# A POOL memset behind every fourth indirect transfer in two stages of a graph network kernel

## The chip, the cores and the metric

The kernel runs on one core of a Trainium2 chip. The metric is the device time of one execution in microseconds: the median of three timed runs. Engines are named as in the profile: PE (TensorE), DVE (VectorE), ACT (ScalarE), POOL (GpSimd) and SP (SyncE, which only issues DMAs here). A difference of about 0.5% is what the measurement can tell from none.

## The reference

There are 100000 nodes with 64 features and 25000 edges `(src, dst)`, sorted by `dst`. Two graph layers follow each other, each with a layer norm and a residual:

```python
edge_index = jnp.stack([src, dst])
h = jnp.maximum(_layernorm(x, axis=-1), 0.0)
x = x + _L0_gnn_ref(h, edge_index, edge_attr_3, edge_weight, ...)
h = jnp.maximum(_layernorm(x, axis=-1), 0.0)
x = x + _L1_gnn_ref(h, ..., src, dst)
```

Layer 0 is an attention over edges with four heads, two sets of logits and a softmax within each receiver. Layer 1 runs three rounds on the result. With `row = src` and `col = dst`, each round is:

```python
f1 = jax.nn.relu(x[row] @ nb_W[l] + nb_b[l])
f2 = jax.nn.relu(x[col] @ self_W[l] + self_b[l])
h = jax.nn.relu(jnp.concatenate([f1, f2], axis=1) @ att1_W[l] + att1_b[l])
log_alpha = (h @ att2_W[l] + att2_b[l])[:, 0]
mask = jnp.clip(jax.nn.sigmoid(log_alpha) * (ZETA - GAMMA) + GAMMA, 0.0, 1.0)
rowsum = jax.ops.segment_sum(mask, row, num_segments=n) + 1e-06
d_inv_sqrt = jnp.clip(rowsum ** (-0.5), 0.0, 10.0)
vals = mask * d_inv_sqrt[row] * d_inv_sqrt[col]
x = jax.ops.segment_sum(vals[:, None] * x[col], row, num_segments=n)
out = out + x
```

So each round needs, for every edge, the features of both ends, and the degree factor of the far end.

## The kernel before

The edges lie in tiles of 128, one edge a partition, and the tiles go four at a time as a chunk (`C = 4`). Layer 0 has 50 chunks, layer 1 has 49 (`NC1`, 196 tiles). The order of work is written out by hand: each engine has one list of instructions, and semaphores tie the lists together.

POOL issues all gathers and scatters as indirect DMAs of 128 rows each, one for each tile. In order: 400 fetches of node rows for layer 0 (L1999, L2008), 64 fetches of ids (L2023), 200 scatters of layer 0's rows (L682), 392 fetches for layer 1 (L1088), then the part that the change touches, in `L1_pool`:

- the **degree fetch** of round 0: for 19 of the 49 chunks (`BROUGHT`), `bring_degrees` (L1076) issues four transfers of one number a row; the other 30 chunks get their factors by a lookup with matmuls. Between these fetches POOL clears the parts of `far` that have been used (L1099, memsets of 128x256, after `z_done` of ScalarE);
- the **far row stage** of round 1: `ahead` (L1108) issues 4 x 49 transfers that bring the far ends' rows of `x` from DRAM into `far`. It waits for the table of stored rows (signal `table` of SP, L1186), and then only for its own landings, five chunks back (`RING = 5`). All 49 chunks of `far` fit, so POOL waits for no consumer;
- the degree fetch of round 1, 19 chunks without clears between them, and then the far row stage of round 2;
- after round 2's aggregation starts, 196 scatters of the output (L1115).

In a far row stage the consumers run as a staged list over the 49 chunks. PE transposes a chunk that has landed (`turn`, L1526), multiplies (`m1`, L1536 and L1537; `m2`, L1544 and L1545; `m3`, L1550), and ScalarE copies or activates each result (L1436, L1441 and L1442, L1449). ScalarE also has the square and the root of a dense layer norm (L412, L417) in the same list, whose other parts are VectorE's (`run_step`, L384 to L403, from L396 to L396 one step), which stream the node rows to the output; SP loads and stores them. In its first 25 steps VectorE also makes two scans of the own rows (L1250). The stage ends with the sigmoid (L1453), read by L1321.

Between two far row stages lies `aggregate_dve`: over 49 chunks, VectorE selects or multiplies the degree factors (L1385, L1391), ScalarE weighs the rows (L1479, signal `z_done`), PE transposes them (L1585), VectorE scans (L1398), PE turns them back (L1600), ScalarE copies them (L1462) and SP stores them.

`den` is a work area of 128x4800 fp32. Its columns from 4288 on are used in layer 0, and by nothing in layer 1.

Of the kernel before, what the change touches and what calls it, by code (L numbers as in the profile page):

```python
# [46 lines left out]
NC1 = T1 // C  # L47
# [22 lines left out]
BROUGHT = [c for c in range(1, T1 // C) if c % 5 in (0, 3)]  # L70
# [21 lines left out]
def build(nc, a, out):  # L92
    ctx = ExitStack()
    with ctx:
        def sb(name, shape, dt=F32):
            return ctx.enter_context(nc.sbuf_tensor(name, shape, dt))

        def sem(name):
            return ctx.enter_context(nc.semaphore(name))
# [27 lines left out]
        den = sb("den", [P, 9 * RW * F + 192])  # L127
# [124 lines left out]
        MR, PF, PB_, MT, DEGR = [den[0:RB1, 2560 + k * 256:2816 + k * 256] for k in range(5)]  # L252
        B1, B2, CARF, CARB = [den[0:1, 3840 + k * 100:3840 + k * 100 + RB1] for k in range(4)]
        X2 = den[0:1, 4240:4242]
        SUM = [G[:, b, 0:2].rearrange("p c d f -> p (c d) f") for b in range(2)]
        link, linkR, full, A1, A2r = [sb(n_, [1, RB1]) for n_ in ("link", "linkR", "full", "both_full", "both_fullR")]
        CR2 = sb("CR2", [1, 2])
# [38 lines left out]
        def signal(name):  # L296

            if name not in s:
                s[name] = sem(name)
            return s[name]  # L300

        def staged(n, stages):

            for i in range(n + max(lag for lag, _ in stages)):
                for lag, fn in stages:
                    if 0 <= i - lag < n:
                        fn(i - lag)
# [10 lines left out]
        def by_pair(t_):  # L318
            return t_.rearrange("p (q h) f -> p q h f", h=2)

        def by_half(t_):
            return t_.rearrange("p (h q) f -> p q h f", h=2)
# [711 lines left out]
        def ring_need(use, i):  # L1034
            k = i % RING
            return rows_in(k) + (16 * C) * ((use - 1) * len(range(k, NC1, RING)) + i // RING + 1)

        def ahead(g, use, order, issue):

            for i, c in enumerate(order):  # L1040
                landed = signal(f"ring{i % RING}")
                if i >= RING:
                    g.wait_ge(landed, ring_need(use, i - RING))
                for u in range(C * c, C * c + C):
                    issue(u).then_inc(landed, 16)

        FORWARD, REVERSED = list(range(NC1)), list(range(NC1))[::-1]

# [18 lines left out]
        def brought_need(l, i):  # L1067
            k = i % 4
            return 16 * C * (len(range(k, NCH, 4)) + l * len(range(k, len(BROUGHT), 4)) + i // 4 + 1)

        def bring_degrees(g, l, i, top):
            landed = signal(f"n_out{i % 4}")
            if i >= 4:
                g.wait_ge(landed, brought_need(l, i - 4))
            for u in range(C * BROUGHT[i], C * BROUGHT[i] + C):
                g.indirect_dma_start(DCc[:, u:u + 1], None, degree_d, bass.IndirectOffsetOnAxis(ap=pos_i[:, u:u + 1], axis=0),  # L1076
                                     bounds_check=top, oob_is_err=False).then_inc(landed, 16)

        def L1_pool(g, top):

# [12 lines left out]
            for i in range(len(BROUGHT) + 1):  # L1093
                if i < len(BROUGHT):
                    bring_degrees(g, 0, i, top)
                upto = max(0, BROUGHT[i] - 3) if i < len(BROUGHT) else NC1
                for c in range(cleared, upto):
                    g.wait_ge(signal("z_done"), c + 1)
                    g.memset(far[:, C * c:C * c + C, :], 0.0)  # L1099
                cleared = upto  # L1100
            g.drain()
            for l in range(1, LAYERS):
                if l == 2:
                    g.wait_ge(signal("degrees_out"), 64)
                    for i in range(len(BROUGHT)):
                        bring_degrees(g, 1, i, top)
                g.wait_ge(signal("table"), l)
                ahead(g, l, REVERSED, lambda u, l=l: g.indirect_dma_start(  # L1108
                    far[:, tile_of(u // C, u % C), :], None, xt_d[l - 1], bass.IndirectOffsetOnAxis(ap=pos_i[:, u:u + 1], axis=0), bounds_check=top, oob_is_err=False))
            for c in range(NC1):  # L1110
                b = c % 2
                g.wait_ge(signal("q2_fin"), c + 1)
                for k in range(C):
                    u = tile_of(c, k)
                    g.indirect_dma_start(out, bass.IndirectOffsetOnAxis(ap=scat_i[1][:, u:u + 1], axis=0), SUM[b][:, k, :], None,  # L1115
                                         bounds_check=top, oob_is_err=False).then_inc(signal(f"f_out{b}"), 16)
# [6 lines left out]
        def tile_of(c, grp):  # L1123
            return C * c + 2 * (grp % 2) + grp // 2
# [193 lines left out]
        def rowsum_dve(v, l):  # L1318
# [20 lines left out]
            v.drain()  # L1339
            v.tensor_tensor(X2, CARF[:, 48::49], full[:, 48::49], ALU.mult)  # L1340
            v.drain()
            v.tensor_tensor(X2, X2, last[:, 48::49], ALU.add)
            v.drain()
            v.tensor_tensor(B2[:, 48::49], X2[:, ::-1], CR2[:, :], ALU.mult)
            v.drain()
# [30 lines left out]
        def aggregate_dve(v, l):  # L1376
# [28 lines left out]
            def final(c):  # L1405
# [4 lines left out]
                if c >= 2:  # L1410
                    v.wait_ge(signal(f"f_out{b}"), 16 * C * (c // 2))
                v.tensor_tensor(SUM[b], bank[6 + b][:, 0:256].rearrange("p (k f) -> p k f", f=F), LR[d][0], ALU.add)
                v.drain()
                v.tensor_tensor(by_pair(SUM[b]), by_pair(SUM[b]), by_half(LR[d][1]), ALU.add).then_inc(signal("q2_fin"), 1)  # L1414
            staged(NC1, [(0, select), (2, scan)] + ([(3, final)] if l == 2 else []))
# [639 lines left out]
```

## Time and profile before

| what | us |
|---|---|
| median of three timed runs | 2740.86 |
| lowest and highest of them | 2736.95, 2749.91 |
| the profiled execution: its span, from the first to the last instruction | 3537.5 |
| POOL busy in it | 1878.2 (53%) |
| DVE busy | 1980.5 (56%) |
| PE busy | 1671.9 (47%) |
| ACT busy | 1197.4 (34%) |

The profiled execution has no other time than its span. It is longer than the timed runs, so its durations are not those of a timed run one by one; the stretches of it are still read for what each engine does and waits for. In the waits, "issue" means that nothing in the profile released the instruction, and "remote", as "another core or an unknown queue" in the chain, that a signal came whose producer had ended long before or isn't known.

### The profile page before, as it was taken

How to read it: one execution, taken by the hardware profiler on the slowest of the kernel's cores; microseconds unless marked ns; L12 is line 12 of the kernel's file. 1: busy time of each engine (PE TensorE's matmuls, PEld its weight loads, DVE VectorE, ACT ScalarE, POOL GpSimd, SP SyncE). 2: the span in 40 equal slices, each digit the busy share in tenths (PEclk: the TensorE clock that was granted, in tenths of full speed). 3: DMA queues.
4: the chain of work that ended last, by engine and by line, in shares of the span. 5: the costliest groups of instructions: out<-in, count | busy, mean ns of one | idle time of the engine just before them, and what ended most of it. 6: DMA issues, size and time to landing. Idle time of an engine off the chain costs nothing.

```text
span 3537.5 us, 33522 instructions
## 1 busy us (share of the span) xinstructions
PE 1671.9 (47%) x8938; PEld 1263.7 (36%) x8938; DVE 1980.5 (56%) x5467; ACT 1197.4 (34%) x2834; POOL 1878.2 (53%) x1863
## 2 busy tenths in 40 slices
PE   1146665662677724445444652126516311565553
PEld 0145554551455423333333431014405200353332
DVE  6757787888666534444443662128707411687554
ACT  0045554551344312222223651014518200354432
POOL 0076776767556566556565657740170677003665
PEclk9977778775788856666766775559858555797655
DMA  0034443440111131111211231013203200233442
GB/s 6 13 87 114 124 115 114 115 115 25 37 45 52 43 81 47 46 47 50 51 35 30 65 87 27 21 33 113 91 8 86 60 24 24 72 123 97 106 102 73
DMA packets 280383, 230.52 MB, mean 65 GB/s; under 512 B 158166, under 2 KB 210316, under 8 KB 280069
## 3 DMA queue, kind: packets, MB, share of 16 engines
q1 hardware_dynamic: 222725, 188.32, 18.8%
q0 software_dynamic: 57472, 40.06, 5.3%
q8 instruction: 75, 1.23, 0.1%
q14 instruction: 111, 0.91, 0.1%
HBM read 155.70 MB, written 84.44 MB: 68 GB/s over the span
## 4 chain that ended last, share of the span: by engine, by line
DVE 31%; another core or an unknown queue 27%; issue 13%; PE 10%; ACT 8%; DVEq 7%; DMA 2%; POOL 2%; SPq 1%; ACTq 1%
PE bank L1575 3%; DVE den L403 2%; DVE den L399 2%; DVE XC L587 2%; DVE dstat L391 2%; DVE regs L403 1%; DVE G L401 1%; DVE XC L577 1%; DVE G L386 1%; DVE den L1385 1%; DVE big L1719 1%; DVEq L385 1%; DVE stat L575 1%; ACT den L1479 1%
## 5 line engine op out<-in xcount | busy, mean ns | idle before, releaser
L1108 POOL DMA_INDIRECT big<-layer_rows,late x392 | 396.2, 1011 | 234.7 <-issue 118.7
L1115 POOL DMA_INDIRECT out<-G,scat_i x196 | 193.7, 988 | 318.8 <-DVE G L1414 260.5
L1999 POOL DMA_INDIRECT regs<-in_x,G x200 | 214.7, 1074 | 230.9 <-DVEq L1851 170.3
L1088 POOL DMA_INDIRECT G<-x_after_layer,own_i x196 | 199.0, 1015 | 190.2 <-DVE VS L1225 132.9
L1076 POOL DMA_INDIRECT late<-degree_factors,late x152 | 152.0, 1000 | 272.9 <-DMA degree_factors<-den 229.7
L2008 POOL DMA_INDIRECT regs<-in_x,G x200 | 220.8, 1104 | 136.8 <-DVE G L542 82.6
L682 POOL DMA_INDIRECT x_after_layer<-big,scat_i x200 | 196.9, 985 | 157.1 <-DVE big L851 101.1
L396 DVE RECIPROCAL bank<-dstat 128x8 f32<-128x8 f32 (+1 forms) x98 | 20.0, 204 | 431.7 <-issue 358.0
L1575 PE MATMUL bank<-regs,SQ 99*128 99x256 bf16 x1308 | 232.0, 349 | 58.5 <-issue 37.5
L1536 PE MATMUL bank<-big,regs 128*128 128x256 f32 x294 | 129.2, 531 | 261.7 <-issue 142.7
L1088 POOL DMA_INDIRECT G<-x_after_layer,far_i x196 | 198.1, 1011 | 62.6 <-issue 62.6
L1385 DVE SCALAR_TENSOR_TENSOR den<-steps,late,bank 128x256 f32<-128x256 f32 x436 | 182.3, 474 | 75.6 <-remote 41.2
L1575 PEld LDWEIGHTS bank<-regs,SQ 99*128 99x128 bf16 x1308 | 157.5, 124 | 117.9 <-issue 46.3
L1479 ACT ACTIVATE den<-big,VAL 128x64 f32<-128x64 f32 x588 | 154.8, 334 | 129.4 <-remote 88.7
L1600 PE MATMUL bank<-ident,big 128*128 128x128 f32 x294 | 78.6, 360 | 246.4 <-ACT TS L1462 127.8
L1398 DVE TENSOR_TENSOR_SCAN big<-regs,big,bank 128x256 f32<-128x256 bf16 x144 | 107.5, 747 | 151.8 <-remote 94.7
L1544 PE MATMUL bank<-den,regs 128*128 128x256 f32 x294 | 118.5, 493 | 130.0 <-issue 109.2
L441 PE MATMUL bank<-regs 128*128 128x128 f32 x784 | 132.3, 320 | 90.6 <-DVE den L399 69.9
L1267 DVE SCALAR_TENSOR_TENSOR regs<-bank,late,steps 128x256 f32<-128x256 f32 x196 | 84.1, 479 | 146.0 <-remote 139.9
L1536 PEld LDWEIGHTS bank<-big,regs 128*128 128x128 f32 x294 | 59.5, 251 | 285.7 <-issue 148.5
L1550 PE MATMUL bank<-den,regs 128*98 128x256 f32 x294 | 102.3, 433 | 122.0 <-issue 109.7
L1522 PE MATMUL bank<-ident,XC 128*128 128x128 f32 x196 | 48.0, 392 | 228.8 <-DVEq L1226 154.8
(425 smaller groups left out, 5305.4 us busy)
## 6 DMA issues: line engine op xcount, KB each, us to landing
den<-in_x SPq DMA_DIRECT2D x96, 256.0 KB
x_after_layer<-den SPq DMA_DIRECT2D x96, 256.0 KB
regs<-x_after_layer SPq DMA_DIRECT2D x96, 256.0 KB
out<-regs SPq DMA_DIRECT2D x96, 256.0 KB
XC<-row_of_far_degree SPq DMA_DIRECT2D x109, 128.0 KB
layer_rows<-TS SPq DMA_DIRECT2D x98, 128.0 KB
regs<-row_of_edge SPq DMA_DIRECT2D x83, 128.0 KB
regs<-sought SPq DMA_DIRECT2D x49, 196.0 KB
```

What stands on the lines that cost most here:

```text
L441: ins = pe.matmul(bank[(3, 6)[d % 2]][:, q * P:(q + 1) * P], XT[d % 2][:, q * P:(q + 1) * P], CM, start=True, stop=True)
L682: g.indirect_dma_start(x1_d, bass.IndirectOffsetOnAxis(ap=scat_i[0][:, u:u + 1], axis=0), big2[:, u, :], None, bounds_check=top, oob_is_er ...
L1076: g.indirect_dma_start(DCc[:, u:u + 1], None, degree_d, bass.IndirectOffsetOnAxis(ap=pos_i[:, u:u + 1], axis=0), bounds_check=top, oob_is_ ...
L1088: g.indirect_dma_start(G[:, b, grp // 2, grp % 2, :], None, x1_d, bass.IndirectOffsetOnAxis(ap=ix[:, u:u + 1], axis=0), bounds_check=top, ...
L1108: ahead(g, l, REVERSED, lambda u, l=l: g.indirect_dma_start(far[:, tile_of(u // C, u % C), :], None, xt_d[l - 1], bass.IndirectOffsetOnAxi ...
L1115: g.indirect_dma_start(out, bass.IndirectOffsetOnAxis(ap=scat_i[1][:, u:u + 1], axis=0), SUM[b][:, k, :], None, bounds_check=top, oob_is_e ...
L1385: v.scalar_tensor_tensor(PICK[k], steps[:, :], far_c[:, u:u + 1], bank[2 + 2 * (j % 2) + k // 2][:, (k % 2) * 256:(k % 2) * 256 + 256], AL ...
L1479: ins = s_.activation(Z[b][:, k, :], far[:, C * c + k, :], ACT.Copy, scale=VAL1[:, C * c + t:C * c + t + 1])
L1536: pe.matmul(bank[2 + b][:, 0:256], wb[:, 0, l, :], ownT[:, 256 * c:256 * c + 256], start=True, stop=True)
L1575: ins = pe.matmul(bank[2 + 2 * b + k // 2][:, (k % 2) * 256:(k % 2) * 256 + 256], OH[b][0:RB1 + 1, k * P:(k + 1) * P], TAB[0:RB1 + 1, part ...
L1999: g.indirect_dma_start(GR[:, c % DEEP, k, 0, :], None, a["x"], bass.IndirectOffsetOnAxis(ap=own0[:, c * C + k:c * C + k + 1], axis=0), bou ...
L2008: g.indirect_dma_start(GR[:, c % DEEP, k, 1, :], None, a["x"], bass.IndirectOffsetOnAxis(ap=far0[:, c * C + k:c * C + k + 1], axis=0), bou ...
```

## The change

After each group of four indirect transfers, in `ahead` (both far row stages) and in `bring_degrees` (both degree fetches), POOL sets a block of 128x512 fp32 in `den` to zero. Nothing reads the block. Each memset waits for the count of those before it and adds one to the same semaphore; the count is worked out from the place in the order (19 degree groups, 49 far groups, 19, 49).

```diff
         X2 = den[0:1, 4240:4242]
+        PACE = den[:, 4288:4800]
...
                 for u in range(C * c, C * c + C):
                     issue(u).then_inc(landed, 16)
+                clear_scratch(g, len(BROUGHT) * use + NC1 * (use - 1) + i)
...
             for u in range(C * BROUGHT[i], C * BROUGHT[i] + C):
                 g.indirect_dma_start(DCc[:, u:u + 1], None, degree_d, bass.IndirectOffsetOnAxis(ap=pos_i[:, u:u + 1], axis=0),
                                      bounds_check=top, oob_is_err=False).then_inc(landed, 16)
+            clear_scratch(g, (len(BROUGHT) + NC1) * l + i)
+
+        def clear_scratch(g, before):
+            if before:
+                g.wait_ge(signal("scratch_clear"), before)
+            g.memset(PACE, 0.0).then_inc(signal("scratch_clear"), 1)
```

## Rows read from the trace of the kernel before

**Rows 1.** The page's head and its chain of waits, by engine.
```profile
span 3537.5 us, 33522 instructions
...
DVE 31%; another core or an unknown queue 27%; issue 13%; PE 10%; ACT 8%; DVEq 7%; DMA 2%; POOL 2%; SPq 1%; ACTq 1%
```

**Rows 2.** Waits of ScalarE: who waited for whom, us in total, times, longest.
```profile
ACT den L1441 <- remote: 175.9, 30, 10.1
```

**Rows 3.** Timelines: start us, us, instruction, in brackets the idle time before it.
```profile
2112.73 0.66 PE L1526 MATMUL bank<-ident,big 128*128 128x128 f32 x2 [3.31 <-DMA big<-layer_rows,late]
...
2113.43 0.38 ACT L1436 ACTIVATE den<-bank 128x256 f32<-128x256 f32 x1 [2.43 <-PE bank L1526]
...
2207.82 0.64 PE L1526 MATMUL bank<-ident,big 128*128 128x128 f32 x2
...
2218.23 0.38 ACT L1436 ACTIVATE den<-bank 128x256 f32<-128x256 f32 x1 [10.72 <-issue]
...
2343.05 1.50 POOL L1108 DMA_INDIRECT big<-layer_rows,late  x1 [0.30 <-issue]
...
2352.80 1.00 POOL L1108 DMA_INDIRECT big<-layer_rows,late  x1 [0.30 <-issue]
...
2354.08 1.06 PE L1537 MATMUL bank<-den,regs 128*128 128x256 f32 x2
2361.73 0.47 ACT L1441 ACTIVATE den<-bank,bias 128x256 f32<-128x256 f32 x1 [8.72 <-remote]
...
2622.49 1.06 ACT L1479 ACTIVATE den<-big,VAL 128x64 f32<-128x64 f32 x4 [38.14 <-remote]
```

**Rows 4.** Stretches: length, then PE, PEld, DVE, ACT, POOL busy, clock, DMA share, GB/s.
```profile
1950.00:2095.00 145.00, 91.72 (x557) 71.06 (x555) 91.23 (x341) 101.04 (x301) 90.60 (x125) 0.78 0.33 70
2095.00:2357.00 262.00, 56.65 (x132) 33.62 (x132) 58.22 (x93) 25.68 (x64) 198.99 (x196) 0.52 0.12 33
2357.00:2539.00 182.00, 113.61 (x456) 85.80 (x456) 146.41 (x249) 88.51 (x233) 0.00 (x0) 0.90 0.33 103
...
2555.00:2660.00 105.00, 15.41 (x82) 10.78 (x80) 12.12 (x51) 14.05 (x38) 74.13 (x75) 0.53 0.05 9
2660.00:2760.00 100.00, 65.00 (x466) 52.27 (x466) 79.26 (x290) 85.93 (x264) 0.18 (x1) 0.88 0.41 90
2760.00:3020.00 260.00, 54.93 (x124) 32.26 (x124) 53.29 (x85) 24.11 (x60) 196.99 (x196) 0.51 0.12 31
```

**Rows 5.** POOL's groups by line: busy us, mean ns of one, idle before and its releasers.
```profile
L1108 POOL DMA_INDIRECT big<-layer_rows,late x392 | 396.2, 1011 | 234.7 <-issue 118.7 <-SPq L1186 115.9
...
L1076 POOL DMA_INDIRECT late<-degree_factors,late x152 | 152.0, 1000 | 272.9 <-DMA degree_factors<-den 229.7 <-issue 43.2
...
L1099 POOL MEMSET big<- 128x256 f32 x49 | 14.6, 326 | 26.3 <-ACT den L1479 26.3
```

**Rows 6.** Timeline of POOL in the degree fetch of round 0, around a pair of clears.
```profile
1989.15 1.00 POOL L1076 DMA_INDIRECT late<-degree_factors,late  x1 [0.30 <-issue]
1990.15 0.58 POOL L1099 MEMSET big<- 128x256 f32 x2
1990.89 1.01 POOL L1076 DMA_INDIRECT late<-degree_factors,late  x1 [0.16 <-issue]
```

**Rows 7.** Timeline of VectorE's dense steps after POOL's stage, with scans and without.
```profile
2396.37 0.18 DVE L396 RECIPROCAL bank<-dstat 128x8 f32<-128x8 f32 x1
...
2401.65 0.18 DVE L396 RECIPROCAL bank<-dstat 128x8 f32<-128x8 f32 x1
...
2499.51 0.21 DVE L396 RECIPROCAL bank<-dstat 128x8 f32<-128x8 f32 x1 [0.37 <-ACT dstat L417]
...
2503.59 0.21 DVE L396 RECIPROCAL bank<-dstat 128x8 f32<-128x8 f32 x1 [0.37 <-ACT dstat L417]
```

**Rows 8.** Timeline of VectorE at the ends of the two far row stages.
```profile
2539.00 0.29 DVE L1321 TENSOR_SCALAR den<-den 98x256 f32<-98x256 f32 x1 [2.47 <-ACT den L1453]
...
3205.10 0.29 DVE L1321 TENSOR_SCALAR den<-den 98x256 f32<-98x256 f32 x1 [2.12 <-ACT den L1453]
```

## The prediction

> **What bounds the kernel now.** I began with the page's head and its chain of waits [rows 1]. The profiled execution took 3537.5 us, its span, and no other time is given around it; the median of the timed runs is 2740.86 us, 796.6 us (23%) less. The chain gives 27% of the span, some 955 us, to "another core or an unknown queue". On one core there is no other core: the waiting instruction was released by a signal whose producer had long finished. So the profiled execution holds more unexplained waiting than its whole excess over the timed runs. That decides how the rest has to be read.
>
> The waits of ScalarE say whose signals are late [rows 2]: its largest, for the matmul result m1 (175.9 us in 30 waits), is marked "remote", the name this view has for such a release. The timelines of the first far row stage shows it directly [rows 3]: at 2112 us the transpose L1526 ends at 2113.39 (2112.73 plus 0.66) and ScalarE's L1436 starts at 2113.43; at 2207 us the same transpose ends at 2208.46 and L1436 starts at 2218.23, 9.8 us late. The lateness outlives its surroundings: POOL's last transfer of the stage ends at 2353.80, m1 at 2355.14, and L1441 still starts only at 2361.73.
>
> The table of stretches shows what that costs in the profile [rows 4]. While POOL issues its 196 transfers (2095 to 2357, again 2760 to 3020), PE runs only 132 and 124 matmul instructions, and 456 follow after the first of these stretches, once POOL has finished. In the degree fetch of round 1 (2555 to 2660) PE runs 82, and one wait of ScalarE lasts 38.14 us [rows 3]. The same work in round 0 (1950 to 2095), where POOL already mixes clears into its fetches, takes 145 us; round 1 takes 205 (two rows). So in the **profile**, unbroken transfers go with late PE signals, and clears between them with nearly prompt ones.
>
> What POOL itself does is simpler [rows 5]. A far row transfer takes 1.011 us, and the idle time ahead of it is 118.7 us over 390, or 0.30: 1.31 us each, 5.26 a chunk of four, 258 us a stage, as the stretch of 262 us says. Its waits are "issue" and, twice, the table of stored rows (SPq L1186). No consumer holds it, as the whole destination fits.
>
> **The change, part by part.** It adds 136 memsets of 128x512 on POOL: 49 in each of two far row stages, 19 in each of two degree fetches. Each first waits for the previous memset, four transfers earlier, which has always ended: that wait is free. Queued behind a memset are only POOL's next transfers; nobody reads the block, so nobody else waits for the memset's signal. No DMA is added, and nothing is moved past SP's queue.
>
> Cost of one. No memset of 512 columns stands in the trace. The nearest row is the pair of 128x256 clears of round 0, the same columns in all, which lasts 0.58 us [rows 6]; one alone has a mean of 326 ns [rows 5]. The transfer behind the pair starts 1.74 us after the one ahead (1990.89 less 1989.15), against 1.30 without it: the pair fills the gap that stands there anyway, and the price is **0.44 us**. The Trainium skill, Perfetto Trace Analysis, section GPSIMD Engine Instruction, says to time GpSimd by start-to-start spacing, not by reported spans; by spans the 98 memsets of the far stages would be 58 us, by spacing 43. I take the spacing, which the rows show. Bounds: below, nothing, where the clear is hidden; above, 0.44 plus the 0.5 us by which the slowest transfer of the stage (1.50 us, [rows 3]) exceeds the usual one, 0.94 us, if VectorE's work can hold a memset as it may have held that transfer. The 49 clears of the trace took their 326 ns beside a VectorE that was busy for 91 of 145 us [rows 4, 5], so I stay at 0.44.
>
> Far row stages. With prompt signals, what ends last? POOL's 258 us, or VectorE's dense step: 5.28 us a step with two scans (2396.37 to 2401.65), 25 times, and 4.07 without (2499.51 to 2503.59), 24 times [rows 7]: 132 + 98 = 230 us. POOL is the longer by 28 us and its last rows are needed by the last matmuls, so its 49 x 0.44 = 21.6 us land on the path: **2 x 21.6 = 43 us**. In the first half VectorE's 5.28 already covers 0.02 us a chunk, under 1 us.
>
> Degree fetches. Round 0 waits for z_done, with 26.3 us of idle time ahead of the clears [rows 5], which covers 19 x 0.44 = 8.4 us. Round 1 issues 76 transfers, 99 us, beside an aggregation that would take about 145 as in round 0 [rows 4]; then POOL waits for the table (115.9 us in the two rounds, [rows 5]). A chunk is fetched each 5.2 us and needed each 145/19 = 7.6; 5.7 still holds. I count 0, and 17 at most if these covers shrink in the timed runs.
>
> Sum for the timed runs: 43 us, so 2740.86 + 43 = **2784 us**. The sum rests on the assumption that the timed runs have prompt signals and POOL at about its profiled pace. In the profile I expect another sign: if 0.44 us of pause lets PE's signals through as in round 0, the far stages fall from 444 and 445 us (from the start of the stretches at 2095 and 2760 to the reader of the sigmoid at 2539.0 and 3205.1, [rows 4, 8]) to 49 x 5.70 + 12 = 291, and round 1's aggregation from 205 to 145: 153 + 154 + 60 = 367 us less profiled span, near 3170, while the timed median rises.
>
> **The rivals.** *Faster: the late signals are in the timed runs too.* For it: they stand in 27% of the chain, and a clear every fourth transfer copies the pattern of round 0, which is quicker by 60 us. Against it: at most 955 - 797 = 158 us of 955 can be left once the excess is taken off, a share of 17%, if lateness is the excess. With share s the change gives 2740.86 + 43 - s x (367 + 43): it breaks even at s = 0.105 and at 0.25 gives 2681 us. The mechanism is PE's signal in the far stages, the price 153 us a stage at s = 1. The Trainium skill, Runtime: NRT & Kernel Launch, section on the preamble/postamble breakdown, has a fixed gap of about 6.2 us between a profile's total and the reported time; by it the timed runs would carry all the waits and s would be near 1, with a time near 2375. Here the gap is 797 us, so the trace disagrees. I give this rival 0.18.
>
> *Hidden: POOL is quicker in the timed runs and VectorE ends last.* The 0.30 us ahead of each transfer may be the profiler's as well. VectorE's 230 us plus 8 to drain equal POOL's 196 transfers plus 12 at 1.15 us each; below that part of the clear is free, and at 1.04 (196 x 1.04 + 21.6 + 12 = 238) all of it. For it: the median leaves room, and the excess need not be waits alone. Against it: 1.30 is the same in tight and loose stretches. Time: about 2746 with the degrees' small share. Chance 0.19.
>
> *Dearer: VectorE holds the memsets.* At 0.94 us each the far stages pay 92 us, and the degree fetches come out of cover for up to 17: 2833 to 2850. The clears of round 0 speak against it, though VectorE reads more from its own memory in the far stages. Chance 0.08.
>
> *The clears do nothing for the signals,* in the profile. That changes the trace but not the sum, as I expect none of the lateness in the timed runs; it is no case of its own.
>
> **How the numbers follow.** The forecast has 0.55: 2784, on its own from 2765 to 2805 (0.2 us a memset either way). Hidden 0.19 reaches down to about 2738; dearer 0.08 starts at the top. Below lies the faster case with 0.18. The range from 2725 to 2825 takes in forecast, hidden, the lower part of dearer and the small gains of the faster case, and leaves out some 0.18. About 0.5%, 14 us, is what a measurement of this kernel can tell from no change. Faster takes the faster rival's 0.18; within 0.5% takes hidden's, with a little from the forecast's low end and less what of hidden costs over 14 us, 0.19; slower 0.63.
>
> **What would show it.** In the changed kernel's profile: memsets of about 0.58 us; transfers around them 1.74 us apart instead of 1.30; POOL's far stretches near 280 us instead of 258. Then PE's matmul count inside these stretches says whether signals became prompt: above 450 of some 590 if so, about 130 if not. A profiled span that falls by hundreds of us beside a timed median that rises would show that the waits belong to the profiled execution. A timed median under 2727 us would make the reading of the gap wrong, and with it the forecast; one within 14 us would say that POOL's pace did not end these stages; one above 2825 that the memsets are not the 0.44 us of round 0.

## The result and the profile after

The changed kernel takes 2794.4 us, the median of four runs (2791.54 to 2797.68); the kernel before, in the four runs beside them, 2742.19. The ratio is 1.0191, with a 95% interval from 1.0170 to 1.0211: slower by 52 us, where 43 were forecast.

The head of the changed kernel's page and its chain by engine:

```profile
span 2795.9 us, 33658 instructions
...
POOL 56%; issue 19%; DVE 9%; PE 6%; DVEq 3%; ACT 2%; DMA 2%; SPq 1%; ACTq 0%; POOLq 0%
```

Beside [rows 1] two things have changed. The 27% of "another core or an unknown queue" are gone, and the profiled execution now has about the length of the other runs: its own time was 2797.68 us, 1.8 more than its span. The span fell by 741.6 us while the time rose by 52. So the trace of before can't be set against this one stage by stage. The first experiment therefore profiled the kernel before once more, unchanged. The head and the chain of that execution:

```profile
span 2751.1 us, 33522 instructions
...
POOL 51%; issue 19%; DVE 10%; PE 8%; DVEq 4%; ACT 4%; DMA 3%; SPq 1%; ACTq 0%; POOLq 0%
```

No late signals here either, and no clear in the code. This second execution is what the changed kernel is compared with from here on.

Stretches from POOL's first fetch of a stage to its first of the next, or to the reader of the sigmoid. The columns are those of [rows 4]: length, then PE, PEld, DVE, ACT and POOL busy, granted clock, DMA share, GB/s. In order: degree fetch of round 0, far stage of round 1, degree fetch of round 1, far stage of round 2; the last two rows are the parts of the far stages up to the end of POOL's last transfer. The kernel before, second execution:

```profile
1667.90:1789.80 121.90, 82.73 (x556) 64.97 (x554) 91.01 (x341) 99.53 (x301) 89.75 (x126) 0.84 0.39 84
1789.80:2059.90 270.10, 162.68 (x588) 119.45 (x588) 204.01 (x341) 123.06 (x296) 201.24 (x196) 0.83 0.34 101
2073.50:2190.60 117.10, 74.17 (x558) 59.54 (x556) 91.16 (x342) 99.42 (x301) 75.85 (x76) 0.92 0.45 87
2190.60:2459.10 268.50, 164.44 (x588) 120.31 (x588) 203.94 (x341) 122.73 (x296) 199.63 (x196) 0.82 0.34 100
...
1789.80:2050.60 260.80, 155.72 (x558) 114.33 (x558) 200.24 (x334) 116.58 (x283) 201.24 (x196) 0.82 0.35 103
2190.60:2449.70 259.10, 157.17 (x557) 115.04 (x558) 200.16 (x334) 116.12 (x282) 199.60 (x196) 0.81 0.35 103
```

The changed kernel, the same six stretches:

```profile
1659.20:1786.40 127.20, 84.08 (x556) 65.40 (x553) 91.50 (x341) 100.29 (x301) 98.41 (x145) 0.84 0.38 80
1786.40:2078.00 291.60, 171.79 (x588) 126.50 (x588) 205.04 (x341) 120.36 (x297) 230.08 (x245) 0.79 0.31 94
2091.90:2209.70 117.80, 78.19 (x558) 62.98 (x556) 91.24 (x342) 99.67 (x301) 86.16 (x96) 0.88 0.39 87
2209.70:2504.00 294.30, 174.54 (x588) 127.78 (x588) 205.10 (x341) 120.87 (x296) 230.76 (x245) 0.78 0.31 92
...
1786.40:2068.70 282.30, 165.09 (x558) 121.37 (x558) 202.15 (x336) 114.92 (x285) 229.56 (x245) 0.78 0.32 95
2209.70:2492.70 283.00, 166.15 (x558) 121.56 (x558) 200.28 (x333) 114.55 (x283) 230.27 (x245) 0.77 0.31 94
```

The lengths of the first four rows, set against each other, answer the question where the time went: 5.3 + 21.5 + 0.7 + 25.8 = 53.3 us, of which 47.3 lie in the far stages. Nothing else in these rounds moved: from the first reader of the sigmoid to the third are 805.3 us (1653.8 to 2459.1) and 858.9 (1645.1 to 2504.0), 53.6 more. The spans differ by 44.8 only, as all that runs ahead of the first reader, which the change leaves as it was, took 8.7 us less in this execution of the changed kernel. One execution is not exact to the microsecond: the degree fetches that hold no added clear took 120.4 to 122.2 us in round 0 and 114.7 to 120.9 in round 1, over the executions of the kernel before and of the variants below that show no late signals. So 5.3 is clear of that spread and 0.7 is not.

POOL's groups in the changed kernel, to set beside [rows 5]:

```profile
L1116 POOL DMA_INDIRECT big<-layer_rows,late x392 | 408.1, 1041 | 124.4 <-issue 113.1 <-SPq L1194 11.3
...
L1085 POOL MEMSET den<- 128x512 f32 x136 | 73.9, 543 | 0.0
L1107 POOL MEMSET big<- 128x256 f32 x49 | 13.7, 329 | 0.8 <-ACT den L1487 0.8
```

And in the second execution of the kernel before:

```profile
L1108 POOL DMA_INDIRECT big<-layer_rows,late x392 | 400.9, 1023 | 145.1 <-issue 118.9 <-SPq L1186 26.2
...
L1099 POOL MEMSET big<- 128x256 f32 x49 | 13.9, 329 | 3.9 <-ACT den L1479 3.8
```

Three terms to read: the memset lasts 543 ns and never waits (idle 0.0); a far transfer is 18 ns longer in the mean, while its median stays at 1.00 us, so a few long ones were added and not a little to each; and POOL's slack, which [rows 5] gave as 115.9 us before the table and 26.3 before its own clears, was only 26.2 and 3.9 in a run without late signals.

POOL's timeline in the changed kernel: inside the first far stage, at the end of the degree fetch of round 0, and at the end of that of round 1.

```profile
1899.68 1.00 POOL L1116 DMA_INDIRECT big<-layer_rows,late  x1 [0.30 <-issue]
1900.67 0.54 POOL L1085 MEMSET den<- 128x512 f32 x1
1901.38 1.00 POOL L1116 DMA_INDIRECT big<-layer_rows,late  x1 [0.17 <-issue]
...
1775.63 0.54 POOL L1085 MEMSET den<- 128x512 f32 x1
1776.09 1.59 POOL L1107 MEMSET big<- 128x256 f32 x6
1778.43 0.31 POOL L1107 MEMSET big<- 128x256 f32 x1 [0.75 <-ACT den L1487]
1786.39 1.00 POOL L1116 DMA_INDIRECT big<-layer_rows,late  x1 [7.64 <-issue]
...
2197.85 0.54 POOL L1085 MEMSET den<- 128x512 f32 x1
2209.67 1.00 POOL L1116 DMA_INDIRECT big<-layer_rows,late  x1 [11.28 <-SPq L1194]
```

The first three rows are the price: 1.70 us from transfer to transfer against 1.30. The memset starts as the transfer ends, and the next transfer follows it by 0.17 us instead of 0.30: 0.54 + 0.17 - 0.30 = 0.41. So 48 of them (the 49th stands behind the stage's last transfer) are 20 us, and 196 transfers longer by 18 ns in the mean are 3.5: 23 together, where the far stages grew by 21.5 and 25.8. In the degree fetch of round 0, 18 of the 19 clears stand ahead of POOL's own clears and not ahead of a transfer; there one costs 0.46 (1775.63 to 1776.09). The last two rows are the end of round 1's degree fetch. The clears delay it, and the table still comes 11.28 us later. In the kernel before, the waits for the table were 7.83 us in round 0 and 18.39 in round 1:

```profile
1789.79 1.00 POOL L1108 DMA_INDIRECT big<-layer_rows,late  x1 [7.83 <-SPq L1186]
...
2171.24 1.00 POOL L1076 DMA_INDIRECT late<-degree_factors,late  x1 [0.30 <-issue]
2190.62 1.00 POOL L1108 DMA_INDIRECT big<-layer_rows,late  x1 [18.39 <-SPq L1186]
```

In round 1 the wait took up most of the delay. It is not all of it cover, though: the table is stored from rows that need the fetched factors. In round 0 POOL waits for the table as long as before (7.64 us, 7.83 before), and yet the stretch is 5.3 us longer.

What ends a far stage is seen in the chain of work followed back from its end. Round 1, the kernel before in its second execution (1789.8 to 2059.9 us), and the changed kernel (1786.4 to 2078.0):

```profile
by line: POOL big L1108 74.1%; issue 22.1%; DMA big<-layer_rows,late 0.9%; PE bank L1545 0.5%; PE bank L1544 0.5%; ACT L1453 0.5%; PE bank L1536 0.3%; PE bank L1537 0.3%; PE bank L1550 0.3%; ACT den L1453 0.2%; ACT den L1449 0.2%; PE bank L
...
by line: POOL big L1116 69.5%; issue 18.2%; POOL den L1085 8.9%; DMA big<-layer_rows,late 0.8%; PE bank L1553 0.4%; PE bank L1552 0.4%; ACT L1461 0.4%; PE bank L1544 0.3%; PE bank L1545 0.3%; PE bank L1558 0.3%; ACT den L1461 0.2%; ACT den
```

POOL's transfers with the gaps ahead of them hold 96% of it before; with the clears (L1085) they hold 97% after. That VectorE is not what ends these stages is also seen in its waits, in us, times, and the longest. In the second execution of the kernel before:

```profile
DVE bank L396 <- ACT dstat L417: 80.9, 57, 3.8
...
DVE VAL L1391 <- DMA late<-degree_factors,late: 6.3, 5, 2.1
```

In the changed kernel:

```profile
DVE bank L397 <- ACT dstat L418: 125.5, 74, 4.2
...
DVE VAL L1399 <- DMA late<-degree_factors,late: 21.7, 20, 2.6
```

VectorE's dense steps wait 44.6 us more for ScalarE, whose list stands still while PE waits for rows: nearly all that the two far stages grew by is new idle time on VectorE. The second row of each is the degree fetch: VectorE now waits 20 times for a factor that POOL brings, where it waited 5 times.

### The profile page after: what moved, and what is told of

Read it like the earlier page. It is cut to its first block, busy times and chain, and to the rows that moved or that the text cites. A ratio compares the mean times of both kernels' runs of the same rounds, so it can differ in the third digit from the quotient of the medians.

```text
span 2795.9 us, 33658 instructions
## 1 busy us (share of the span) xinstructions
PE 1606.3 (57%) x8938; PEld 1261.2 (45%) x8938; DVE 1979.0 (71%) x5467; ACT 1220.1 (44%) x2834; POOL 1952.6 (70%) x1999
## 4 chain that ended last, share of the span: by engine, by line
POOL 56%; issue 19%; DVE 9%; PE 6%; DVEq 3%; ACT 2%; DMA 2%; SPq 1%; ACTq 0%; POOLq 0%
POOL big L1116 15%; POOL G L1096 13%; POOL regs L2016 7%; POOL regs L2007 7%; POOL out L1123 7%; POOL late L1078 4%; POOL den L1085 2%; PE bank L1007 2%; DVE big L1727 2%; DVEq L1726 1%; PE bank L1016 1%; PE bank L998 1%; PE bank L663 1%; DVE bank L838 1%; ACT regs L652 0%
## 5 line engine op out<-in xcount | busy, mean ns | idle before, releaser
L1116 POOL DMA_INDIRECT big<-layer_rows,late x392 | 408.1, 1041 | 124.4 <-issue 113.1
L2007 POOL DMA_INDIRECT regs<-in_x,G x200 | 202.6, 1013 | 231.0 <-DVEq L1859 170.4
L2016 POOL DMA_INDIRECT regs<-in_x,G x200 | 221.8, 1109 | 62.7 <-issue 60.3
L1534 PE MATMUL bank<-ident,big 128*128 128x128 f32 x196 | 51.9, 357 | 243.8 <-DMA big<-layer_rows,late 243.8
L593 ACT ACTIVATE SQ<-XC 128x512 f32<-128x512 f32 x99 | 62.3, 629 | 291.1 <-DVE XC L578 291.0
L442 PEld LDWEIGHTS bank<-regs 128*128 128x128 f32 x784 | 112.7, 221 | 130.8 <-issue 129.7
L1534 PEld LDWEIGHTS bank<-ident,big 128*128 128x128 f32 x196 | 24.0, 171 | 289.0 <-issue 288.8
L1444 ACT ACTIVATE den<-bank 128x256 f32<-128x256 f32 x147 | 56.1, 382 | 219.6 <-PE bank L1534 219.6
L530 PE MATMUL bank<-regs 128*128 128x196 bf16 x800 | 125.2, 300 | 26.4 <-DVE regs L546 23.2
L1477 ACT ACTIVATE SQ<-XC,row_of 128x512 bf16<-128x512 bf16 x109 | 78.0, 715 | 133.7 <-DMA XC<-row_of_far_degree 119.5
L1530 PEld LDWEIGHTS bank<-ident,XC 128*128 128x128 f32 x196 | 33.3, 207 | 222.8 <-issue 222.8
```

What stands on the lines that cost most here:

```text
L442: ins = pe.matmul(bank[(3, 6)[d % 2]][:, q * P:(q + 1) * P], XT[d % 2][:, q * P:(q + 1) * P], CM, start=True, stop=True)
L530: pe.matmul(o_, GE[b][h][:, k * P:(k + 1) * P], LT[:, h, part, :], start=(h + part == 0), stop=False)
L1116: ahead(g, l, REVERSED, lambda u, l=l: g.indirect_dma_start(far[:, tile_of(u // C, u % C), :], None, xt_d[l - 1], bass.IndirectOffsetOnAxi ...
L2007: g.indirect_dma_start(GR[:, c % DEEP, k, 0, :], None, a["x"], bass.IndirectOffsetOnAxis(ap=own0[:, c * C + k:c * C + k + 1], axis=0), bou ...
L2016: g.indirect_dma_start(GR[:, c % DEEP, k, 1, :], None, a["x"], bass.IndirectOffsetOnAxis(ap=far0[:, c * C + k:c * C + k + 1], axis=0), bou ...
```

## The experiments

**The kernel before, unchanged, profiled again.**

> The kernel before, unchanged, profiled once more. If the late PE signals belonged to that one profiled execution, the span is near the timed 2742 us and ScalarE's L1436 follows the transpose within 0.1 us in the far stages. If they belong to every profile of this program, and the clears removed them, the span is near 3500 us again, with some 130 PE matmul instructions inside a far stage.

2752.91 us with a span of 2751.1 (rows above); the other 17 runs of it in this group have a median of 2749.08. The stretch of round 1's far stage took 270.1 us instead of 444, and PE ran all 588 matmul instructions in it, without a clear. The lateness belonged to that one execution. A third profile of the kernel before was taken later:

> The kernel before once more, for a third profiled execution. If the late signals of the first are of single executions: a span near 2750, as in the second. If they come in a good share of profiled executions: a span of 3000 or more is as likely.

2744.66 us, span 2742.9, no late signals; and none of the 61 runs of the unchanged kernel beside these experiments took more than 2757.26 us. Nor had any of the nine profiles of the changed kernel and its variants: each span is within 4 us of the median of that kernel's runs.

**One place at a time.** In each variant the counts of the clears that are left are worked out anew. The clears in the far stages alone:

```diff
             for u in range(C * BROUGHT[i], C * BROUGHT[i] + C):
...
-            clear_scratch(g, (len(BROUGHT) + NC1) * l + i)
```

> Clears in the two far row stages alone, 98 of the 136. Theory 1 (POOL's spacing grows by 0.43 to 0.44 us a clear and POOL ends these stages): plus 42 to 43 us, near 2785 us. Theory 2 (each of the 136 clears costs the same 52/136 = 0.38 us wherever it stands): plus 37.6 us, near 2780 us. Theory 3 (VectorE covers the first half of a stage): plus 20 to 30 us.

2794.88 us (2788.02 to 2798.22), ratio 1.0161 [1.0134, 1.0187]: 2749.08 x 0.0161 = 44 us. And in the degree fetches alone:

```diff
                 for u in range(C * c, C * c + C):
                     issue(u).then_inc(landed, 16)
-                clear_scratch(g, len(BROUGHT) * use + NC1 * (use - 1) + i)
```

> Clears in the two degree fetches alone, 38 of the 136. Theory 1 (POOL paces a part of these stretches as well): plus 9 to 10 us, near 2751 us. Theory 2 (0.38 us each): plus 14.6 us, near 2757 us. If the fetches are hidden as the prediction's likeliest value had it: no change, 2742 us within 5.

2755.49 us (12 runs), ratio 1.0023 [1.0010, 1.0036]: 6 us, not 0. The two parts add up to 50 of the 52, which is the whole within their intervals. The 6 were then split by round, with `if l == 0:` or `if l == 1:` ahead of the clear in `bring_degrees`. Round 0:

> The 19 clears stand in the degree fetch of round 0 alone, where POOL's clears of used parts had only 3.9 us of idle time ahead of them in the second profiled execution of the kernel before. Theory 1 (that cover is too small, round 1's is not): about +5.5 us of the +6.4 that both fetches cost, ratio near 1.002. Theory 2 (the cost is shared evenly by the two fetches): +3.2. The recorded prediction: 0.

2754.52 us (12 runs) beside 2748.43, ratio 1.0026 [1.0014, 1.0037], or 7 us. POOL's clears of used parts in it, and VectorE's wait for the brought factors:

```profile
L1107 POOL MEMSET big<- 128x256 f32 x49 | 13.7, 329 | 0.9 <-ACT den L1487 0.9
...
DVE VAL L1399 <- DMA late<-degree_factors,late: 16.1, 17, 2.3
```

Round 1:

> The 19 clears stand in the degree fetch of round 1 alone, whose end waits for the table of stored rows. Theory 1: 0 to +1 us, ratio 1.000. Theory 2: +3.2 us. The recorded prediction: 0.

2746.16 us (12 runs), ratio 0.9993 [0.9981, 1.0005]: nothing, or 1.4 us at most. So the degree fetches' cost is round 0's. In the changed kernel the first of its 76 fetches and the last start 115.5 us apart, against 107.2 in the second execution of the kernel before. The stretch grew by 5.3 of these 8.3 us (127.2 against 121.9). The other 3 were taken up by what the aggregation lagged behind the fetches, as POOL's wait for `z_done` shows, which fell from 3.9 to 0.8. The chain of that stretch, followed back from its end, in the kernel before (second execution) and in the changed kernel:

```profile
by line: POOL late L1076 18.8%; PE bank L1575 15.8%; issue 14.1%; ACT den L1479 12.4%; DMA layer_rows<-TS 12.3%; ACT TS L1462 5.4%; PE bank L1600 4.9%; PE bank L1585 3.5%; DMA late<-degree_factors,late 3.1%; ACTq L1470 2.6%; ACT SQ L1469 2.
...
by line: POOL late L1078 55.7%; issue 16.9%; POOL big L1107 7.9%; POOL den L1085 7.2%; DMA layer_rows<-TS 2.9%; DVE den L1393 1.9%; DMA late<-degree_factors,late 1.8%; ACT den L1487 1.3%; DVE big L1406 1.2%; PE bank L1608 1.0%; ACT TS L1470
```

Before, the aggregation's own work ends the stretch, and the fetches hold a fifth of the chain (in the third execution a third, 31.9%). With the clears they hold more than half: they have become what the table waits for. In round 1, where POOL has no clears of used parts to make, the fetches start 97.7 us apart from first to last, and 104.9 with the added clears; both still lie within the aggregation's own 117. The chain shows how near that is to its end: the fetches of round 1 hold 46.6% of it in the changed kernel, and 3% or less before.

**The length of the clear.** With half the columns, `PACE = den[:, 4288:4544]`:

> The same 136 clears, of 256 columns. Theory 1: 0.33 us behind the transfer and 0.16 after, less the 0.30 gap, 0.19 us each: far stages 98 x 0.19 = 19 us, degree fetches 2 to 3: 2771 us. Theory 2 (cost by itself, little by length): plus 40 us or more, near 2790 us.

2771.8 us (4 runs), ratio 1.0075 [1.0058, 1.0092], or about 21 us. POOL around one of its clears:

```profile
1902.35 0.99 POOL L1116 DMA_INDIRECT big<-layer_rows,late  x1 [0.30 <-issue]
1903.34 0.34 POOL L1085 MEMSET den<- 128x256 f32 x1
1903.84 1.00 POOL L1116 DMA_INDIRECT big<-layer_rows,late  x1 [0.17 <-issue]
```

1.49 us, a price of 0.19. With one column, `PACE = den[:, 4288:4289]`, all 136 clears and their signals kept:

> The same 136 clears, of one column (128x1) instead of 512. Theory 1 (a clear costs what it is longer than the gap that stands behind a transfer anyway): a one-column memset took 0.1 us in the trace, transfer 1.00 plus 0.10 plus 0.16 is 1.26 us, under the usual 1.30, so no cost: 2749 us within 6, perhaps 5 less. Theory 2 (an added instruction with its wait and signal costs by itself, about 0.38 us of the 0.54): plus 35 to 50 us.

2748.26 us (11 runs) beside 2747.32 (21), ratio 0.9996 [0.9987, 1.0005]. The instruction, its wait and its signal cost nothing that these runs can tell; the columns are the cost. With two clears of 512 columns per group, the second waiting for the first:

```diff
+                for k in range(2):
+                    clear_scratch(g, 2 * (len(BROUGHT) * use + NC1 * (use - 1) + i) + k)
...
+            for k in range(2):
+                clear_scratch(g, 2 * ((len(BROUGHT) + NC1) * l + i) + k)
```

> Two clears behind each fourth transfer, the second waiting for the first. The second finds no gap to fill. Theory 1: it adds its whole 0.54 us and the wait for the first one's signal, 0.1 or so, in the far stages 98 x 0.6 = 59 us and in the degree fetches up to 38 x 0.6 = 23 more: 2855 to 2880 us. Theory 2 (0.38 us for any clear): plus 104 us over before, near 2846 us.

2875.78 us (4 runs), ratio 1.0466 [1.0437, 1.0494]. POOL around a pair and at the start of round 2's far stage, and VectorE's wait:

```profile
1904.68 1.00 POOL L1118 DMA_INDIRECT big<-layer_rows,late  x1 [0.30 <-issue]
1905.67 1.12 POOL L1087 MEMSET den<- 128x512 f32 x2
1906.95 1.00 POOL L1118 DMA_INDIRECT big<-layer_rows,late  x1 [0.16 <-issue]
...
2257.21 1.00 POOL L1118 DMA_INDIRECT big<-layer_rows,late  x1 [8.60 <-SPq L1196]
...
DVE bank L397 <- ACT dstat L418: 180.4, 91, 5.0
```

2.27 us, a price of 0.97 for the two: the first has the free 0.13 us (0.30 less 0.17), the second has nothing. The far stages took 319.1 and 322.8 us, 49.0 and 54.3 more than before; the degree fetches 138.3 and 125.9, 16.4 and 8.8 more. In round 1 the fetches, now 115.1 us from the first start to the last, outgrow the cover too, and POOL still waits 8.60 us for the table. So of that wait's 18.39 us in the kernel before only some 8 were cover (an estimate: the last fetch there starts 19.4 us before the far stage, and in none of the eleven profiles without late signals less than 10.7).

**A shorter gap?** If a memset of one column shortened the gap ahead of the next transfer, one behind every transfer could make the kernel faster than before. The clear went into the loop of `ahead`, with none in the degree fetches:

```diff
                 for u in range(C * c, C * c + C):
                     issue(u).then_inc(landed, 16)
+                    clear_scratch(g, C * (NC1 * (use - 1) + i) + u - C * c)
```

> A one-column clear behind each of the 392 far row transfers, none in the degree fetches. Theory 1: spacing 1.26 instead of 1.30 us, 392 x 0.04 = 16 us less, 2733 us. Theory 2: spacing grows by 0.1 us or more, plus 39 us or more. If the gap after a transfer is of fixed length whatever follows: plus 392 x (0.10 + 0.16) = 100 us.

2748.51 us, ratio 1.0002 [0.9992, 1.0012]. The gain did not come:

```profile
1900.45 1.00 POOL L1115 DMA_INDIRECT big<-layer_rows,late  x1 [0.19 <-issue]
1901.45 0.12 POOL L1084 MEMSET den<- 128x1 f32 x1
1901.75 1.00 POOL L1115 DMA_INDIRECT big<-layer_rows,late  x1 [0.19 <-issue]
```

1.00 + 0.12 + 0.19 is again 1.30 us. After one column the gap is 0.19, not the 0.16 of [rows 6], so the two together fill the 0.30 and no more. No version here beats the kernel before.

## Why the prediction was right, and where it was not

The direction, the main place and the mechanism there held, by its own steps:

- *The price of a clear, 0.44 us by spacing from the pair of two.* Measured: 0.40 in the timeline; 0.45 and 0.50 from the parts of the far stages up to the last transfer's end (282.3 less 260.8 and 283.0 less 259.1, each over the 48 clears with a transfer behind them), where the transfers' 18 ns are in it. The memset itself took 0.54, not 0.58. That 44 was measured beside the 43 of the far stages is in part luck: at 0.40 the 96 clears make 38 of it, and some 7 (392 x 18 ns) are longer transfers, which the forecast put at nothing. The Trainium skill, Perfetto Trace Analysis, section GPSIMD Engine Instruction, has GpSimd timed by start-to-start spacing. The runs agree: the 96 clears would be 52 us by spans and are 38 by spacing, with the transfers' 7 then 59 or 45, and the clears in the far stages alone cost 44 [37, 51].
- *POOL ends the far stages, VectorE's 230 us do not.* Shown: the stages grow with each length of the clear, VectorE's wait for ScalarE grows with them (80.9, 125.5, 180.4 us), POOL holds nearly the whole chain of a far stage, and such a stage without late signals is POOL's 260.8 us plus 9.3. The prediction had 258 and 12, of which the 12 came from no row.
- *Hidden* falls: the gap ahead of a transfer is 0.30 us in all three executions of the kernel before, also in the two whose length is that of the timed runs. *Dearer* falls at its price: the 136 memsets lasted 538 to 551 ns, so nothing held one. A small part of it may stand in the transfers' 18 ns. Far transfers of 1.2 us or more were 12 of 392 in the second execution of the kernel before and are 36 in the changed kernel; 30 of the 36 ran beside VectorE's L404, as 110 of all 392 did. That VectorE held them is likely by this and not shown.

Two slips in its sums change nothing: 98 x 0.58 us is 57 and not 58, and 2503.59 less 2499.51 is 4.08 and not 4.07. Three steps missed:

- **The degree fetches at 0.** The term was 6 us, within its bound of 17 and, as far as the runs can tell, all in round 0. The cover was read from an execution that the prediction's own first paragraph put 797 us above the timed runs: 26.3 us of idle time ahead of the clears there, 3.9 in one without late signals. Together with the far stages' 44, this is why 52 were measured and not 43. Round 1's 0 was right, partly by luck: the aggregation takes 117 us and not 145, and of the wait for the table that was named as cover only some 8 us are one.
- **The pause that lets PE's signals through.** The prediction took the pattern "unbroken transfers, late signals; clears between them, prompt ones" for a mechanism of the profile and expected a profiled span near 3170. The changed kernel's was 2795.9, and the unchanged kernel's 2751.1 and 2742.9. PE's count inside POOL's stretch, named as the sign, is 558 with the clears and 558 without them: the sign could not tell the two apart. That clears do anything for the signals is not shown by any run. The second reading, that the waits were no part of the timed runs, is borne out: both profiles whose length is that of the timed runs are free of them.
- **The rule about the gap between span and time.** The faster rival was weighed by setting the median of other runs against the profiled execution's span, 797 us, and calling that a disagreement with the Trainium skill (Runtime: NRT & Kernel Launch, the preamble/postamble breakdown, a fixed gap of about 6.2 us). That set two different executions against each other. Where an execution's own time is known, its gap to its own span is fixed and small: 1.8 us (2797.68 less 2795.9; 2752.91 less 2751.1; 2744.66 less 2742.9). So the trace agrees that there is a fixed gap and not with the page's figure: there the profile's total is the longer of the two, here the execution's time is, beside a span from the first to the last instruction, so the two need not measure the same thing. The first profiled execution has no time of its own on record; what it shows is that it differed from the other executions. The faster rival's chance of 0.18 rested on a share of lateness in ordinary executions; the two later profiles show none.

## What to carry to other kernels

Where one engine issues transfers back to back and its last transfer ends the stage, each instruction put between them costs its own length less the part of the gap that it fills; take that price from start-to-start spacing and multiply by the places that have a transfer behind them. Read a stage's cover (idle time ahead of a wait) only from an execution whose span is near the timed median; if the only profile is far above it, take the covers as bounds, not as terms. An engine's wait behind a delayed step is cover only as far as what releases it does not hang on that step itself. The table hangs on the fetched factors: with two clears POOL still waited 8.60 us for it in round 1, and the stretch was already 8.8 us longer. Follow the chain back through the stretch in each round apart, and see how much of it the step holds.

## What the runs showed of the hardware

- The gap behind an indirect transfer on POOL overlaps a memset: 0.30 us to the next transfer, 0 to a memset, 0.16 to 0.19 from a memset to the next transfer. So a clear of one column (0.12 us) is free, and the price grows with the columns: 0.19 at 256, 0.40 at 512, 0.97 for two of 512.
- One of three profiled executions of the same program ran 786 us and more above the other two (3537.5 beside 2751.1 and 2742.9), with late PE signals at lines where the other two have none [rows 2, 3]. It was not tried to bring this about again, and its cause stays open.
- With the transfers spread out, PE waited longer between its matmuls, and its mean granted clock over the far stage of round 1 (1 is 2.4 GHz, its lower level is 1.2) was 0.83 in the kernel before, 0.79 with the clears and 0.75 with two clears each, and its busy time for the same 588 instructions was 162.68, 171.79 and 188.11 us. Little of that shows in the kernel's time, since PE waited for rows: behind POOL's last transfer the far stages took 9.3 and 9.4 us before, and 9.3 and 11.3 with the clears. What the last 2 us are stays open.
